# Pairwise interaction tower: couples of fields with fp32 operands in two batch passes, against one field over the whole batch with operands split into two fp32r parts

## What was changed

A unit is now one field with all four blocks of the batch (as many blocks as 1,024 columns hold), and only the last two fields (1 and 0) are run in two batch halves. The weights come in loads of up to 1,024 columns, written twice, into partitions 0 to 63 and 64 to 127 of `w_raw`. ScalarE copies them to `w` as fp32r (the high part), and VectorE overwrites partitions 64 to 127 with raw minus high (the low part). The gathered field is copied by two DMAs into `twice`, turned by TensorE in four blocks, copied out as the high part of `xT`; TensorE then takes the high part away in the same PSUM bank, by a product with minus the identity, and ScalarE copies the rest out as the low part. Each product is then two fp32r products over 128 partitions, with the high and with the low part of `x`, added up in PSUM. The gathers of 18 fields are issued in one row, the others one field at a time between GpSimd's sums. The shares of the four routes move, and the first layer of the tower is done early on five z groups, its result carried into the last products by the identity.

```diff
+F32R = mybir.dt.float32r
...
-PASSES = 2
...
-W_SLOTS = 3
+D_SLOTS = 2
+R_SLOTS = 2
+W_SLOTS = 6
...
-TURN_BACK = 6
-GATHER_FROM, GATHER_STEP = 44, 1.6
-SHARES = [(0, 0.22, 0.2, 0.0), (50, 0.2, 0.16, 0.35), (176, 0.16, 0.16, 0.6)]
+AHEAD = 2
+LOW_AFTER = 2
+TURN_FROM, TURN_BACK, TURN_GAP = 24, 8, 3
+COPY_BACK = 5
+GATHER_FIRST, GATHER_BACK = 18, 18
+LAST_FIELDS = 2
+SHARES = [(0, 0.3, 0.15, 0.0), (50, 0.29, 0.14, 0.4), (150, 0.29, 0.14, 0.5)]
...
+    units, loads = [], []
+    most = 2 * BANK // E
+    parts = [(range(N - 2, LAST_FIELDS - 1, -1), [(0, BB)]),
+             (range(LAST_FIELDS - 1, -1, -1), [(c, BB // 2) for c in range(0, BB, BB // 2)])]
+    at_w = at_z = 0
+    for fields, sets in parts:
+        chunks = []
+        for i in fields:
+            j = i + 1
+            while j < N:
+                n = min(most, N - j)
+                if not chunks or loads[-1]["width"] + n * E > most * E:
+                    loads.append({"at": at_w, "width": 0, "first": None})
+                chunks.append({"i": i, "j": j, "n": n, "load": len(loads) - 1, "w": loads[-1]["width"], "z": at_z})
+                loads[-1]["width"] += n * E
+                at_w += n * E
+                at_z += n
+                j += n
+        for first, count in sets:
+            for chunk in chunks:
+                blocks = min(count, most // chunk["n"])
+                blocks = 4 if blocks >= 4 else 2 if blocks >= 2 else 1
+                for c in range(first, first + count, blocks):
+                    load = loads[chunk["load"]]
+                    load["first"] = len(units) if load["first"] is None else load["first"]
+                    load["end"] = len(units) + 1
+                    units.append(dict(chunk, c=c, blocks=blocks, cols=blocks * chunk["n"] * E))
+    return units, loads
...
-    def width(q):
-        return (N - 1 - 2 * couples[q]["k"]) * E
+        return max(u for u in range(NU) if units[u]["c"] < (s + 1) * PER and units[u]["c"] + units[u]["blocks"] > s * PER
...
-                at = place(at, ("group", s, g))
-        if s + 1 < PASSES:
-            for m in range(M1):
-                at = place(at + 3, ("layer1", s, m))
-            at += 4
-            for m in range(M2):
-                at = place(at + 4, ("layer2", s, m))
-            place(at + 6, ("layer3", s, 0))
+    for i in range(FIRST - 1, -1, -1):
+        if i > TURN_FROM:
+            bank_at.setdefault(begins[i], []).extend([("x", i, 0), ("x_low", i, 0)])
+            taken_up.add(begins[i])
         else:
-            assert LATE and LATE[0] > 0
-            for m in range(M1):
-                at = place(at, ("part", s, m))
-    bank_order = [("x", 0, 0)] + [e for u in range(NU + 1) for e in bank_at.get(u, [])]
+            at = max(begins[i] - TURN_BACK, begins[i + 1] + 1)
+            at = place(at, ("x", i, 0))
+            place(min(at - 1 + TURN_GAP, begins[i] - 1), ("x_low", i, 0))
+    steps = sorted((u, n) for u in bank_at for n in range(len(bank_at[u])))
+    for (u, n), (v, m) in zip(steps, steps[1:]):
+        if bank_at[u][n][0] == "x":
+            assert bank_at[v][m] == ("x_low", bank_at[u][n][1], 0)
+            taken_up.update(range(u, v + 1))
+    at = [0, 0]
+    for g in range(EARLY):
+        for s in range(HALVES):
+            at[s] = place(max(at[s], group_end(s, g) + 8), ("group", s, g))
+    after = max(at)
+    for s in range(HALVES):
+        for m in range(0, M1, 2):
+            after = place(after, ("part", s, m))
+    assert after < group_end(0, G - 1)
+    after = 0
+    for g in LATE:
+        after = place(max(after, group_end(0, g) + H_LAG + 2), ("group", 0, g))
+    for m in range(0, M1, 2):
+        after = place(after, ("layer1", 0, m))
+    after = place(after, ("layer2", 0, 0))
+    place(after, ("layer3", 0, 0))
+    for u in [u for u in bank_at if u > NU]:
+        bank_at.setdefault(NU, []).extend(bank_at.pop(u))
+    bank_order = [("x", FIRST, 0), ("x_low", FIRST, 0)] + [e for u in range(NU + 1) for e in bank_at.get(u, [])]
...
+    split_at = {}
+    for w in range(AHEAD, NL):
+        first = loads[w - AHEAD]["first"]
+        split_at.setdefault(("high", first), []).append(w)
+        split_at.setdefault(("low", min(first + LOW_AFTER, loads[w]["first"] - 1)), []).append(w)
...
-    gathers = [(q, f, c) for q in range(NQ) for f in (2 * couples[q]["k"] + 1, 2 * couples[q]["k"])
-               for c in range(couples[q]["s"] * PER, (couples[q]["s"] + 1) * PER)]
-    early = N * PER
+    load_at, copy_at = {}, {}
+    for l in range(R_SLOTS, NL):
+        free = [u for (what, u), now in split_at.items() if what == "low" and l - R_SLOTS in now]
+        load_at.setdefault(max([0] + free), []).append(l)
+    for u in range(NU):
+        for what, i, _ in bank_at.get(u, []):
+            if what == "x":
+                copy_at.setdefault(u if i > TURN_FROM else max(u - COPY_BACK, begins[min(i + 2, FIRST)]), []).append(i)
     gather_at = {}
-    for n in range(early, len(gathers)):
-        gather_at.setdefault(min(int(GATHER_FROM + (n - early) * GATHER_STEP), NU - 1), []).append(n)
+    for f in range(N - 1 - GATHER_FIRST, -1, -1):
+        gather_at.setdefault(max(begins[f] - TURN_BACK - GATHER_BACK, 0), []).append(f)
...
-        xT = sb("xT", [P, X_SLOTS, PB])
-        w = sb("w", [P, W_SLOTS, (N - 1) * E])
+        twice = sb("twice", [P, D_SLOTS, BB, 2, E])
+        xT = sb("xT", [P, X_SLOTS, 2, B], F32R)
+        w_raw = sb("w_raw", [P, R_SLOTS, 2 * BANK])
+        w = sb("w", [P, W_SLOTS, 2 * BANK], F32R)
         prod_v = sb("prod_v", [P, V_SLOTS, 2 * BANK])
...
+        minus = sb("minus", [P, P], F32R)
...
+            def load(l):
+                if l >= R_SLOTS:
+                    wait_low(sp, l - R_SLOTS)
+                at, width = loads[l]["at"], loads[l]["width"]
+                for half in (0, E):
+                    sp.dma_start(w_raw[half:half + E, l % R_SLOTS, 0:width],
+                                 param[:, at:at + width]).then_inc(raw_in[l % R_SLOTS], 16)
+            def copy(i):
+                sp.wait_ge(gathered[i], 16 * BB)
+                n = FIRST - i
+                if n >= D_SLOTS:
+                    sp.wait_ge(abank_full, bank_count[("x", i + D_SLOTS, 0)])
+                for t in (0, 1):
+                    sp.dma_start(twice[:, n % D_SLOTS, :, t, :], emb[:, :, i, :]).then_inc(copied[n % D_SLOTS], 16)
+            for l in range(R_SLOTS):
+                load(l)
...
-            for q in range(W_SLOTS, NQ):
-                load(q)
+            copy(FIRST)
+            for u in range(NU):
+                for l in load_at.get(u, []):
+                    load(l)
+                for i in copy_at.get(u, []):
+                    copy(i)
...
-            def gather(n):
-                q, f, c = gathers[n]
-                pool.indirect_dma_start(
-                    emb[:, c, f, :], None, tables[f],
-                    bass.IndirectOffsetOnAxis(ap=rows_id[:, c, f:f + 1].bitcast(U32), axis=0),
-                ).then_inc(gathered[q], 16)
-            for n in range(early):
-                gather(n)
+            def gather(f):
+                for c in range(BB):
+                    pool.indirect_dma_start(
+                        emb[:, c, f, :], None, tables[f],
+                        bass.IndirectOffsetOnAxis(ap=rows_id[:, c, f:f + 1].bitcast(U32), axis=0),
+                    ).then_inc(gathered[f], 16)
+            for f in range(N - 1, N - 1 - GATHER_FIRST, -1):
+                gather(f)
             for u in range(NU):
...
-            def turn_x(q):
-                s, k = couples[q]["s"], couples[q]["k"]
-                pe.wait_ge(gathered[q], 16 * 2 * PER)
+            def turn_x(i):
+                n = FIRST - i
+                pe.wait_ge(copied[n % D_SLOTS], 32 * (n // D_SLOTS + 1))
                 take_abank()
-                for c in range(PER):
-                    last = pe.transpose(abank[:, c * P:(c + 1) * P],
-                                        emb[:, s * PER + c, 2 * k:2 * k + 2, :].rearrange("p i e -> p (i e)"), ident[:])
+                for c in range(BB):
+                    last = pe.matmul(abank[:, c * P:(c + 1) * P], twice[:, n % D_SLOTS, c].rearrange("p t e -> p (t e)"),
+                                     ident[:], start=(c == 0), stop=(c == BB - 1))
                 last.then_inc(abank_full, 1)
+            def turn_x_low(i):
+                if i == FIRST:
+                    pe.wait_ge(minus_ready, 1)
+                take_abank()
+                pe.matmul(abank[:], minus[:], xT[:, i % X_SLOTS, 0, :], start=False, stop=True,
+                          skip_group_check=True).then_inc(abank_full, 1)
             def turn_group(s, g):
...
+                pe.matmul(to, ident[:], h1[:, s, m, :], start=True, stop=False)
+                for g in LATE:
                     last = pe.matmul(to, w1[0:rows_of(g), g, m * P:(m + 1) * P], zT[0:rows_of(g), s, g, :],
...
                 if what == "x":
```

(175 more changed lines are left out.)

99 lines of the change are left out of this document (22 added, 77 removed).

## The program it belongs to

```python
e = stack([tbl_0[ids[:, 0]], ..., tbl_39[ids[:, 39]]], axis=1)      # 512 x 40 x 64, fp32
p, q = e[:, rowidx], e[:, colidx]                                   # the 780 pairs i < j
z = einsum('bie,fie,bif->bi', p, param, q)                          # param 64 x 780 x 64
h = concatenate([z, dense_ctx], axis=1)                             # 512 x 796
h = maximum(h @ W_top1 + b_top1, 0)                                 # 512
h = maximum(h @ W_top2 + b_top2, 0)                                 # 256
y = h @ W_top3                                                      # 512 x 1
```

## The kernel as it stood

| what | value |
|---|---|
| time, median of 3 (lowest to highest) | 513.43 us (512.9 to 518.8) |
| the profiled execution, its time | 503.34 us |
| its span | 501.5 us |
| granted TensorE clock, mean | 0.915 |
| PE busy | 410.2 us, 82% |
| VectorE (DVE) busy | 345.2 us, 69% |
| ScalarE (ACT) busy | 174.0 us, 35% |
| GpSimd (POOL) busy | 237.3 us, 47% |

### Its profile

The page is one execution under the profiler, slowest core; times in us unless marked ns, Lnnn a source line. Parts: engine busy times, 40 slices in busy tenths (PEclk is TensorE's granted clock), DMA queues, the critical chain, the costliest instruction groups (busy, mean ns, idle before and its releaser), DMA issues.

```text
span 501.5 us, 5930 instructions
## 1 busy us (share of the span) xinstructions
PE 410.2 (82%) x1756; PEld 226.9 (45%) x1756; DVE 345.2 (69%) x420; ACT 174.0 (35%) x1271; POOL 237.3 (47%) x240
## 2 busy tenths in 40 slices
PE   0678868998998998888699768788889988769788
PEld 0344444545444444445465434544444443435544
DVE  0236787999887869877555266476898998749900
ACT  1122453436252335334402322243624433231321
POOL 6777777753653645634643243244533444424200
PEclk9987799999997979987889889889999999889976
DMA  7334243332331230001413022222232211000000
GB/s 221 79 80 113 76 142 91 100 98 90 99 103 22 96 115 11 14 18 25 119 46 89 21 65 68 71 82 86 62 115 93 75 50 82 3 0 0 1 0 0
DMA packets 13755, 34.11 MB, mean 68 GB/s; under 512 B 4991, under 2 KB 6271, under 8 KB 12700
## 3 DMA queue, kind: packets, MB, share of 16 engines
q1 hardware_dynamic: 8604, 28.49, 17.7%
q0 software_dynamic: 5120, 5.25, 5.1%
HBM read 33.73 MB, written 0.00 MB: 67 GB/s over the span
## 4 chain that ended last, share of the span: by engine, by line
PE 54%; DVE 22%; ACT 10%; issue 9%; POOL 3%; DMA 1%; DVEq 0%; ACTq 0%
PE upsum L434 32%; PE vbank L413 11%; ACT prod_s L556 8%; DVE prod_h L511 7%; DVE z L497 7%; PE abank L374 5%; DVE prod_s L511 4%; DVE prod_v L511 4%; POOL emb L319 3%; PE upsum L374 2%; PE abank L353 1%; PE upsum L472 1%; ACT xT L533 1%; PE abank L368 1%; DMA emb<-tbl,rows_id 0%
## 5 line engine op out<-in xcount | busy, mean ns | idle before, releaser
L434 PE MATMUL upsum<-w,xT 64*128 64x512 f32 (+6 forms) x920 | 265.2, 602 | 39.4 <-DVE prod_h L511 16.9
L556 ACT ACTIVATE prod_s<-prod_s 128x64 f32<-128x64 f32 x599 | 143.6, 241 | 211.5 <-DVE prod_s L511 211.5
L434 PEld LDWEIGHTS upsum<-w,xT 64*128 64x128 f32 x920 | 108.6, 202 | 159.0 <-issue 73.0
L333 POOL TENSOR_TENSOR prod_h<-prod_h 128x512 f32<-128x512 f32 (+8 forms) x74 | 84.9, 1148 | 187.2 <-DVE prod_h L511 187.0
L319 POOL DMA_INDIRECT emb<-tbl,rows_id x160 | 151.7, 948 | 43.6 <-issue 38.5
L511 DVE TENSOR_TENSOR prod_h<-upsum,emb 128x1024 f32<-128x1024 f32 (+9 forms) x110 | 120.2, 1099 | 62.7 <-PE upsum L434 62.5
L556 ACT ACTIVATION_READ_ACCUMULATOR prod_s<-prod_s 128x1 f32 x599 | 111.7, 187 | 0.0
L511 DVE TENSOR_TENSOR prod_v<-upsum,emb 128x1024 f32<-128x1024 f32 (+10 forms) x76 | 74.8, 990 | 48.4 <-PE upsum L434 48.4
L413 PEld LDWEIGHTS vbank<-prod_h,ident 128*128 128x128 f32 x576 | 75.5, 212 | 29.2 <-issue 16.0
L413 PE MATMUL vbank<-prod_h,ident 128*128 128x128 f32 (+6 forms) x576 | 82.3, 302 | 3.5 <-DVE prod_h L511 3.2
L497 DVE TENSOR_REDUCE z<-prod_v 128x16 f32<-128x1024 f32 (+10 forms) x76 | 74.6, 982 | 0.0
(11 more groups left out here) (25 smaller groups left out, 49.8 us busy)
## 6 DMA issues: line engine op xcount, KB each, us to landing
emb<-tbl,rows_id POOLq DMA_INDIRECT x160, 2.5
w<-param SPq DMA_DIRECT2D x2, 1248.0 KB
w<-param SPq DMA_DIRECT2D x2, 1184.0 KB, 5.1
w<-param SPq DMA_DIRECT2D x2, 1120.0 KB, 5.3
w<-param SPq DMA_DIRECT2D x2, 1056.0 KB
w<-param SPq DMA_DIRECT2D x2, 992.0 KB, 4.7
w<-param SPq DMA_DIRECT2D x2, 928.0 KB, 4.6
w<-param SPq DMA_DIRECT2D x2, 864.0 KB
```

Source lines behind the costliest of these rows:

```text
L333: pool.tensor_tensor(p[:, :, 0, :], p[:, :, 0, :], p[:, :, 1, :], ALU.add).then_inc(halved, 1)
L434: last = pe.matmul(upsum[u % U_TILES][:, bank, 0:hi - lo], xT[rows, d["q"] % X_SLOTS, (c % PER) * P:(c % PER + 1) * P], w[rows, d["q"] % W ...
L556: last = act.activation(ring[:, at:at + E], ring[:, at:at + E], ACT.Copy, accum_out=z[:, d["c"] + r, DC + d["z"] + q:DC + d["z"] + q + 1])
```

## Expected

The prediction took VectorE to become the bound: 380 us busy, 38 idle at the start, 25 in the tail and 32 lost to waits make 475 profiled; with the timed median's 10 us offset, it gave 484 us, range 448 to 525.

## Measured

The kernel now needs 33.7% more time.

| | before | after |
|---|---|---|
| median | 513.17 us (501.02 to 520.51, 10 runs) | 670.87 us (668.65 to 674.97, 10 runs) |
| ratio, 95% interval | | 1.337 (1.332 to 1.342) |
| profiled span | 501.5 us | 667.3 us |
| granted TensorE clock | 0.915 | 0.803 |
| TensorE, VectorE, ScalarE, GpSimd busy | 410, 345, 174, 237 us | 450, 399, 328, 251 us |

The kernel became 158 us slower, median against median. The kernel before ran now near 502 us and now near 513 to 520 us; the ratio takes only the executions near 502 us, against which the loss is 169 us.

A forecast was written before the change was run, and what follows sets the result against it.

The forecast's parts named there:

- the 32 us that the forecast put down as lost in between by waits for x, weights and buffers: Between start and tail: VectorE loses 32 us waiting for x, weights and buffers, one of the terms of the 475 us profiled.
- VectorE would become the bound: Whole kernel: VectorE, about 380 us busy, becomes the bound, where TensorE and VectorE bounded by turns before.
- A split product of 512 columns takes about 0.4 us, as a paired fp32 product does.: TensorE's stream: if two records over 128 rows take about 0.4 us, the 390 half tiles stay near 160 us.
- The rival that a record would stay at 0.40 us: TensorE's stream: 780 records take 310 us, TensorE needs 475, the kernel 540; slower by over 2% had 0.17.
- VectorE's busy time goes to 380 us.: VectorE: busy from 345 to about 380 us; sums cut about 20, 49 low halves at 1.1 us add some 55.
- ScalarE at some 330 us is just under.: ScalarE: about 900 short sums at 0.24 us and copies for both splits, some 330 us, just under VectorE.
- The start idles for 38 us because of the gathers.: First 75 us: four gathers of 0.95 us per field bring only 18 fields, so idle time stays near 38 us.
- The tail idles for 25 us.: End of the kernel: 25 us in the tail, one of the terms of the 475 us profiled.
- 10 us are added because the median before lay 10 us over the profiled execution.: Profiled to timed: the median before is 10 us over the profiled execution, so 475 us profiled becomes 484.

## Afterwards

### Why the prediction was wrong

The forecast was 484 us (448 to 525), faster; measured were 670.87 us, against 513.17 us before, 158 us slower.

**The main cause is the split of the operands into high and low parts.** With the copies of x issued early in both, the kernel takes 639.53 us with the split and 511.56 us without it: 128 us. In the two profiles VectorE is busy for 76 us of that (399.1 against 323.3) and idle for the other 52. The second cause is the place of the copies of x in SyncE's queue, behind weight loads that wait for VectorE (without the split, for TensorE): 31 us with the split (670.87 to 639.53) and 34 us without it (545.81 to 511.56). The two make 159 us: all of the 158 between the medians, and all but 10 of the 169 against the executions of the kernel before near 502 us. For those 10 us no cause was found. The batch order, the gathers and the moved shares of the sums, which stay when the split is undone, cost no more than that together.

**The step that failed** is the 32 us that the forecast put down as lost in between by waits for x, weights and buffers. It was a remainder and was read from nothing. VectorE was idle in between for 181 us: 79.3 from 60 to 183 us, 51.3 from 183 to 340, 27.1 from 340 to 540 and 23.5 from 540 to 600. The kernel before already had 95 us of it (stretch, busy us and instructions of TensorE, its weight loads, VectorE, ScalarE and GpSimd, clock, DMA):

```profile
60.00:470.00 410.00, 348.81 (x1544) 190.79 (x1544) 314.95 (x379) 154.76 (x1171) 193.51 (x189) 0.93 0.22 66
```

The forecast took a third of these and gave no reason but that VectorE would become the bound. It did not become so: even with the split undone and the copies early VectorE idled for 101 us from 60 to 450 us. With the 95 us left as they were, the forecast's own sum would have been 548 us (an estimate), outside its range. The rest is the split: the sum took an added operation at its busy time on its own engine, but the split put four more handovers into the making of the operands (x, before only turned and copied out, is now also reduced to its low part by TensorE and copied out again by ScalarE; the weights, before used as loaded, pass through ScalarE and then VectorE), each in the queue of an engine that has other work ahead of it. For the 14 fields 38 to 25, whose x is turned only at the unit that needs it and whose copy stands behind the weight loads of that unit, these follow one another with nothing to hide them: that is latency and not throughput, and could be read from the diff.

The other steps:

- *A split product of 512 columns takes about 0.4 us, as a paired fp32 product does.* The equality was right, the figure was not. The 0.40 us came from a line of twelve records (a record is one instruction as the profile shows it, and a product is two), four of which were 64 columns wide. With all records 512 wide a paired fp32 product took 0.50 us (1.99 us for four) and a split one 0.50 us (3.00 us for six), so the 390 half tiles are 195 us and not 160 (an estimate). The rival that a record would stay at 0.40 us is refuted; it took 0.25 us. So the split buys TensorE nothing: two records over 128 rows last as long as one fp32 product that already ran two at a time on 64 rows. One fp32 product that ran alone in the kernel before took 1.12 us:

```profile
94.53 1.12 PE L434 MATMUL upsum<-w,xT 64*128 64x512 f32 x2
```

  The Trainium skill, page FP8 and Floating Point Precision, section TensorE Precision Notes, has true fp32 as four passes through the array; the trace fits it so far as the lone fp32 product lasts over twice as long as the two fp32r records, and the pairing had won that back already.
- *VectorE's busy time goes to 380 us.* It went to 399 us. The low halves of the weights took 70.9 us instead of 55: the 780 pairs fill 64 loads and not 49, and the full ones took 1.37 us and not 1.1. With them left out (their slots keep the high part) the kernel took 582.32 us against 639.53: 57 us.
- *ScalarE at some 330 us is just under.* The size was right, 328 us. That it would not matter was wrong: it is one queue in order, and the copies of x stand in it behind short sums of 3 to 4 us a tile that wait for VectorE.
- *The start idles for 38 us because of the gathers.* VectorE idled 18 us in the first 20 us and 32 us in the next 40, 50 in all, and as much with the split undone and the copies early. The gathers were counted at 0.95 us each; one began only every 1.25 us, so 18 fields took some 90 us and not 75.
- *The tail idles for 25 us.* Measured 38 us, VectorE busy 30 of the last 68.
- *10 us are added because the median before lay 10 us over the profiled execution.* After the change the median lay 2 us over it (670.87 against 669.08), so this term had 8 us too much.

How the 128 us of the split divide is only partly shown. Without the low part of x the kernel, copies late, took 591.1 us, 80 us less; without the low half of w, copies early, 57 us less, each in one run. The two were taken from different kernels and sum to more than 128 us, so they do not simply add. Turning x earlier with the whole split kept gave 25 us, so a longer look-ahead wins back a fifth. What the lower clock adds was not measured apart. Between 60 and 183 us it was granted at 0.60 after the change, at 0.76 with the copies early, and at 0.58 with the split undone and the copies late, with TensorE shown busy for 72, 77 and 81 of the 123 us.

### What to carry to other kernels

A split into high and low parts pays only where it shortens the stream of the engine that bounds. Here fp32 products already ran in pairs on half the rows, and the new work and the new handovers bought nothing. Before adding an operation to the making of an operand, follow one operand from its load to its use through each engine's queue, and add what stands ahead of it there; for the operands that are not made ahead of time, that sum is a term of the forecast, not a remainder. Start the term for waits from the idle time that the trace before shows, and give a reason for every part of it that is to go. In a line of the timeline look at the width of each record before dividing by their number. A DMA that depends only on early data should not stand behind one that waits for late data.

### What the runs showed of the hardware

VectorE's subtraction of the low half reads two tensors in SBUF, and it is slowed by GpSimd. From the timeline of the kernel after, first VectorE and then GpSimd:

```profile
70.90 0.76 DVE L554 TENSOR_TENSOR w<-w_raw,w 64x576 fp32r<-64x576 f32 x1
...
341.57 2.41 DVE L554 TENSOR_TENSOR w<-w_raw,w 64x576 fp32r<-64x576 f32 x1
```

```profile
342.07 1.28 POOL L385 TENSOR_TENSOR prod_h<-prod_h 128x512 f32<-128x512 f32 x1
```

576 columns took 2.41 us while GpSimd halved a product, and 0.76 us at 70.90 us, before GpSimd's first halving at 244.9 us. The median of all the subtractions, full ones among them, is 1.22 us. GpSimd suffers too. These are its halvings (duration ns least, median, most), with the subtraction and, in the second fence, without it.

```profile
L385 POOL TENSOR_TENSOR prod_h<-prod_h x73: 457/1272/2324, 244.9 to 632.4; 128x512 f32<-128x512 f32 x56, 128x320 f32<-128x320 f32 x3, 128x384 f32<-128x384 f32 x3, 128x448 f32<-128x448 f32 x3
```

```profile
L385 POOL TENSOR_TENSOR prod_h<-prod_h x73: 455/1273/1311, 203.7 to 546.2; 128x512 f32<-128x512 f32 x56, 128x320 f32<-128x320 f32 x3, 128x384 f32<-128x384 f32 x3, 128x448 f32<-128x448 f32 x3
```

The longest halving falls from 2.32 to 1.31 us once VectorE no longer subtracts. The Trainium skill, page SBUF — State Buffer, section SBUF: two separate sides, says that a VectorE operation with two SBUF inputs and a GpSimd operation that reads SBUF take turns at a shared pair of ports, each held for a whole instruction; this trace agrees. VectorE's products with one operand in PSUM, 1.22 us, are as long as before. What this cost the kernel was not measured apart.
